# The order in which SyncE issues the FIR's shifted copies of V and the inverse of the sequence in front

**Profile.** The page is one execution under the profiler, slowest core; times in us unless marked ns, Lnnn a source line. Parts: engine busy times, 40 slices in busy tenths (PEclk is TensorE's granted clock), DMA queues, the critical chain, the costliest instruction groups (busy, mean ns, idle before and its releaser), DMA issues. The chain is left out here.

```text
span 2600.1 us, 26305 instructions
## 1 busy us (share of the span) xinstructions
PE 2059.9 (79%) x8136; PEld 1226.0 (47%) x8136; DVE 1462.0 (56%) x2690; ACT 830.4 (32%) x1100; POOL 905.9 (35%) x517
## 2 busy tenths in 40 slices
PE   3289999999999968888885499999699871989910
PEld 0033334334344424344332299999455451668810
DVE  5676676776763111555554488888455437434434
ACT  4354555464544414332332000000123340212213
POOL 5988878879774000000000000000123200720055
PEclk9999999999999988999997655555688865999955
DMA  5222222222220003444445422222212020169922
GB/s 200 98 88 92 82 82 87 84 75 95 77 89 17 1 18 97 106 106 106 105 111 127 110 85 85 85 85 85 36 17 24 1 99 24 50 190 290 291 70 80
DMA packets 230111, 237.01 MB, mean 91 GB/s; under 512 B 114994, under 2 KB 183346, under 8 KB 229906
## 3 DMA queue, kind: packets, MB, share of 16 engines
q1 hardware_dynamic: 210578, 217.15, 28.4%
q0 software_dynamic: 5632, 12.59, 1.5%
q10 hardware_dynamic: 13824, 6.30, 0.8%
HBM read 159.97 MB, written 50.86 MB: 81 GB/s over the span
## 5 line engine op out<-in xcount | busy, mean ns | idle before, releaser
L569 POOL TENSOR_TENSOR read<-state,crow 128x1024 f32<-128x1024 f32 x128 | 304.9, 2382 | 133.4 <-DVE state L614 126.1
L614 DVE TENSOR_TENSOR_SCAN state<-decay,p_b 128x1024 f32<-128x1024 f32 x128 | 292.0, 2281 | 35.4 <-POOL read L569 28.1
L579 POOL TENSOR_TENSOR X<-X,read 128x1024 f32<-128x1024 f32 x128 | 303.1, 2368 | 0.1
L366 PE MATMUL p_ffn<-act,h 128*128 128x512 f32 x512 | 232.2, 603 | 0.0
L382 PE MATMUL p_ffn<-gate,h 128*128 128x512 f32 x512 | 228.0, 593 | 0.0
L814 PE MATMUL p_fir<-shifted,wfir 128*32 128x512 f32 x1024 | 130.6, 668 | 70.6 <-DMA shifted<-V 70.6
L830 PE MATMUL p_zc<-X,wconv 128*128 128x512 f32 x384 | 170.2, 603 | 19.9 <-DVE wconv L941 19.9
L930 POOL TENSOR_TENSOR kdiag<-ks,rk 32x1024 f32<-32x1024 f32 x8 | 20.9, 2611 | 429.0 <-ACT rk L905 429.0
L607 DVE TENSOR_TENSOR p_b<-p_b,dtx 128x1024 f32<-128x1024 f32 x128 | 155.2, 1213 | 14.9 <-PE p_b L305 14.9
L305 PE MATMUL p_b<-parts,select 96*128 96x512 bf16 x256 | 87.8, 429 | 89.7 <-DVE state L614 78.0
L366 PEld LDWEIGHTS p_ffn<-act,h 128*128 128x128 f32 x512 | 98.8, 193 | 112.4 <-issue 106.1
(11 more groups left out here) (238 smaller groups left out, 3774.4 us busy)
## 6 DMA issues: line engine op xcount, KB each, us to landing
crow<-c_scratch SPq DMA_DIRECT2D x128, 512.0 KB, 3.6
wts<-in_experts SPq DMA_DIRECT2D x96, 384.0 KB, 4.2
scan_in<-record_scratch SPq DMA_DIRECT2D x32, 768.0 KB, 4.3
record_scratch<-rec SPq DMA_DIRECT2D x8, 2560.0 KB, 11.6
shifted<-V SPq DMA_DIRECT2D x128, 128.0 KB, 2.5
slot_scratch<-zeros SPq DMA_DIRECT2D x12, 512.0 KB, 5.7
xin<-slot_scratch SPq DMA_DIRECT2D x96, 64.0 KB, 4.1
result_scratch<-ys ACTq DMA_DIRECT2D x96, 64.0 KB, 3.9
```

Of the source, the lines that this page charges most:

```text
L366: mm = nc.tensor.matmul(p_ffn[:, ffn_bank(f, 4 * KT + i), :], h1[:, k, m * 128:(m + 1) * 128], act0[:, h, k, :], start=(k == 0), stop=(k = ...
L569: nc.gpsimd.tensor_tensor(read[:, k % 2, :], state[:, k % 2, :], crow[:, k % CROWS, :], ALU.mult).then_inc(s_read, 1)
L579: nc.gpsimd.tensor_tensor(x, x, read[:, k % 2, :], ALU.add).then_inc(s_added, 1)
L614: nc.vector.tensor_tensor_scan(state[:, k % 2, :], decay[:, k % 8, :], p_b[:, k % 2, :], 0.0, ALU.mult, ALU.add).then_inc(s_state, 1)
```

**Starting point.**

| | before |
|---|---|
| time of the runs, us | 2603.76 (2601.42 to 2606.13) |
| profiled execution: its time, us | 2601.94 |
| its span, us | 2600.1 |
| TensorE busy, share of the span | 79% |
| VectorE | 56% |
| ScalarE | 32% |
| GpSimd | 35% |
| mean granted clock of TensorE | 0.839 |
| DMA, mean | 91 GB/s |

**Reference program.**

```python
q = silu(dwconv(hs @ q_proj_w.T, q_conv_w)); k = silu(dwconv(hs @ k_proj_w.T, k_conv_w))
v = silu(dwconv(hs @ v_proj_w.T, v_conv_w)); beta = sigmoid(hs @ b_proj_w.T)
# per head and chunk of 32 tokens, q and k normalised, kb = k * beta:
A = where(strict_lo, kb @ k.T, 0)
Tinv = solve_triangular(eye + A, eye, lower=True, unit_diagonal=True)
u = Tinv @ (v * beta); w = Tinv @ kb
# later: a scan over the chunks with q, k, u, w
long_ = dwconv(v.reshape(b, l, H * DV), fir_long_w)      # 31 taps per channel
```

**Patch.** In SyncE's program the 16 copies of V for sequence b, with their wait for the FIR of b - 1, stand ahead of the output of the inverse of b - 1. All waits and transfers are the same ones; only their order on this engine differs.

```diff
             def step(b, e, i):
                 sp.wait_ge(s_zread, 12 * b + 6)
                 if started(b):
-                    inverse_out(b - 1)
                     sp.wait_ge(s_fir, 2 * b)
                 for s in range(SHIFTS):
                     for g in range(BLOCKS):
                         sp.dma_start(shifted[s * DH:(s + 1) * DH, g, DH - s:DH - s + S],
                                      V[g * DH:(g + 1) * DH, bass.ds(b * ROW + PAD, S)]).then_inc(s_shift, 16)
+                if started(b):
+                    inverse_out(b - 1)
                 sp.wait_ge(s_masked, 8 * (b + 1))
```

**After the run.** Run time went down by 2.6%.

The changed kernel takes 2535.19 us (median of 4, 2534.0 to 2537.73), the kernel before 2602.59 us (2600.87 to 2606.13). The ratio is 0.974, with a 95% interval of 0.9729 to 0.9752: 67.4 us less. The profiled execution took 2535.58 us; its span is 2533.7 us.

A forecast was written before the change was run, and what follows sets the result against it. The prediction took TensorE to set the stage's pace, pausing for V's copies held behind the inverse on SyncE. Six waits, 41.2 us, plus 10.7 us at the stage's end made 51.9 us off 2603.8, so 2552 us; range 2544 to 2562 us.

The forecast's parts named there:

- TensorE sets the pace of this stage, but six waits of 6.9 us for the copies go, 41.2 us: TensorE, once per pass: with V's copies issued before the inverse is ready, six waits of 6.9 us vanish, 41.2 us.
- A pause costs its idle time and nothing more: TensorE's waits for the copies: each counted at 6.9 us of idle time, with no term for slower matmuls behind it.
- TensorE without its pauses might be granted less: TensorE's clock: remaining 51 us per pass grow by a sixth, about 68 us, giving 2620 us; slower by over 0.2%: 0.02.
- The triangles of sequence 7 leave 10.7 us sooner: End of the stage: triangles no longer behind the 16 copies on SyncE, so VectorE's last solve begins 10.7 us earlier.
- The inverse and the triangles slow each other a little: SyncE's transfers: inverse and triangles go out back to back and may slow each other a little; no size given.
- The copies lie there long before TensorE asks: V's copies: issued from 1166.1 to about 1176.8 us, before the inverse is ready, in the tile long before TensorE needs them.
- No other engine takes the pace over; VectorE's waits are for ScalarE's norms, which come earlier with TensorE: VectorE: idle 186.8 us in seven waits for ScalarE's norms, which follow TensorE, so no engine replaces it as the limit.
- The scan behind the stage is unchanged: The scan after this stage: expected to be unchanged, with no term in the sum.

**Why the prediction was wrong.**

The kernel fell from 2602.6 to 2535.2 us, by 67.4 us. The prediction was 2552 us, that is 51.9 us less, with a range of 2544 to 2562 us, which did not hold the result. The waits that it named did go; what a wait costs was wrong.

**Main cause.** Once in each pass TensorE stood still for about 6.9 us, because SyncE held the shifted copies of V, and the records behind them, behind the inverse of the sequence in front. Counted on TensorE, each such pause was worth 9.5 us: 6.9 of waiting and 2.5 because the granted clock had fallen to 1.2 GHz, at which the first part of the long FIR behind the pause took 5.3 us instead of 2.8. The new order removed six of them, and each pass went from 58.0 to 48.5 us, 56.8 us in all. The end of the stage gave 11.0 us more, where VectorE's last solve no longer waits behind the copies. With a pause of 7.1 us put back into the changed kernel, on another engine's semaphore and with the copies long in place, the first part of the FIR took 5.1 us at a granted clock of 0.53, the passes 58.0 us, and the kernel 2594.3 us.

**Step by step.**

- *TensorE sets the pace of this stage, but six waits of 6.9 us for the copies go, 41.2 us.* The waits went: none of them is in the trace after. TensorE sets the pace only there, where it is busy for 47.6 of 48.5 us of a pass. Before, TensorE was busy for 50.3 of 58.0 us, and the pace came from two loops through SyncE's program order: from one inverse over the copies and the FIR to the next, and from one inverse over the copies and the records behind them to the next.
- *A pause costs its idle time and nothing more.* This step failed. The sum priced a pause at its idle time alone, put the slower matmuls behind it at nothing, and took the clock only as a danger: TensorE without its pauses might be granted less. It was the other way round. The granted clock over a pass was 0.94 with the pauses and is 1.00 without. The missing term is 6 x 2.54 = 15.2 us; 51.9 + 15.2 = 67.1 us, which leaves 0.3 of the 67.4 measured. The kernel that showed the cost by itself is the changed one with a pause of 7.1 us put back: 9.5 us per pass. The number stood in the trace of before: the first part of the FIR took 2.78 us in the pass where it had no pause in front, and 5.24 to 5.35 us in the six where it had.
- *The triangles of sequence 7 leave 10.7 us sooner.* Right. The wait of VectorE for them fell from 29.47 to 18.54 us, and the stretch from the last but one inverse to the scan by 11.0 us. With the new order for sequence 7 alone the trace shows 10.7 us there and the passes unchanged, and the kernel took 2591.8 us.
- *The inverse and the triangles slow each other a little.* Yes: issuing the triangles took 3.6 to 4.0 us instead of 2.9 to 3.1. It cost nothing that can be seen in the end of the stage, which came out 11.0 us shorter.
- *The copies lie there long before TensorE asks.* So in the six passes; for the last FIR it still waits 5.9 us, off the path that sets the end.
- *No other engine takes the pace over; VectorE's waits are for ScalarE's norms, which come earlier with TensorE.* The first half is right after the change, but by luck, as its reason was a misreading. Before the change VectorE's scaling started in six of the seven waits when the records of the sequence in front (its scaled q, k and v) had left VectorE's tile and landed in DRAM, 0.3 to 0.9 us after ScalarE's operand was done. SyncE issues these records behind the copies too, and the prediction did not look at them. The change moved the copies ahead of both the inverse and the records, and so shortened both loops at once; the records now land 0.0 to 0.5 us before the operand is done. Where only the first loop was shortened, little came of it: with the pause filled by seven extra matmuls in the kernel before, the FIR's first part went back to 2.78 us in five passes of six, yet the time fell by 6 us and not by 15, as the scaling still started as long after the inverse as before, when the records had landed.
- *The scan behind the stage is unchanged.* Nearly: from its first load to the end of the kernel took 2.0 us more.

The Trainium skill, "TensorE: Matmul & The Clock Gate", Part 1, says of TensorE's clock that "the default state is throttled, and activity releases the throttle". The traces agree: 0.50 behind a pause of 6.9 us, 1.00 after 5.3 us of work, and 1.00 throughout where there is no pause. The same page, under "HAM oscillation", describes this pattern, a wait for a DMA in each round of a loop that makes each round start slow. The trace before agrees: one wait of 6.9 us in each pass, and 0.50 to 0.54 in the FIR's first part behind it.

**What stays open.** That the landing of the records started VectorE's scaling, in the kernel before and in the one with the pause filled, was read from times and from the code's wait, and not tried. And why a pause of 3.1 us cost clock in two passes and not in the other four was not settled.

**What to carry to other kernels.**

Price a pause of TensorE by its idle time and by the slower matmuls behind it: compare the duration of one group of matmuls where it has a wait in front with one where it has none, and read the granted clock in windows of a few microseconds there, since the mean over a pass (0.94) hides it. On an engine that issues transfers in program order, each wait holds up everything behind it; put what can be released early (here the copies, possible 24 us sooner) ahead of what comes late, and ask for each transfer behind it who waits for its landing. Before pricing one wait in such a loop, look for another that closes at nearly the same time: the wait that the profile names may not be the last, and with only one of two shortened little is gained. Here the loop through the records is hidden by 0.0 to 0.5 us a pass now, so one may expect that further savings on TensorE in this stage would meet it at once; no run tried it. The end of a stage has a path of its own: the same swap gave 11.0 us there by way of VectorE's last solve, where TensorE's wait was worth nothing.

**What the runs showed of the hardware beyond that.**

Issuing the 16 copies took SyncE 10.2 to 11.4 us in both kernels, 0.6 to 0.7 us each, so their place in its order mattered by 10.7 us though each landed 2.4 us after issue. The Trainium skill, "DMA: Bandwidth & Descriptors", "Anatomy of one DMA — SWDGE (gpsimd) path", puts the reason for the order so, in a section on transfers that GpSimd issues: "any semaphore wait happens on the issuing sequencer before dispatch". The traces agree: while SyncE waited for the inverse in the kernel before, none of the 16 copies was issued, though their source and their tile were free for 21 us; so it was on SyncE's queue as well.

A pause of 3.09 us in each pass was enough to lower the clock for a while in two passes of six (4.48 and 4.21 us instead of 2.78 for the FIR's first part, at granted clocks of 0.62 and 0.66), one of 7.1 us in six of six.
